# A fused Mamba, MLP and mixture-of-experts layer: later PSUM evacuations, table sessions and top-2 steps in a hand-ordered pipeline

## The chip, the cores and the metric

The kernel runs on one core of a Trainium2 chip. The metric is the time of one execution on the device, in microseconds; several executions were timed, and the median is quoted.

## What is computed

The input is a batch of 4 images of 256 channels and 64 by 64 pixels, read as 4 sequences of 4096 tokens. The layer is, cut to what matters:

```python
x_norm = layernorm(x_flat)                      # over 256 channels
xs = four chunks of 64 channels
xz = xs @ W_in.T                                # x half and z half, 128 channels each
xc = silu(causal depthwise conv of 4 taps over the x half + b_conv)
dt = softplus(dt part of xc @ W_xproj.T, times W_dt.T, + b_dt)
h_t = exp(dt * A) * h_(t-1) + dt * B_t * xc     # 128 channels, 16 states each
y = (sum over states of h_t * C_t + xc * D) * silu(z)
yn = layernorm(y @ W_outp.T); yn = gelu(yn @ W_fc1.T) @ W_fc2.T + skip * xs
o = silu(batchnorm(W_out of the four chunks)) ; x1 = x + o
tokens = layernorm(x1); top 2 of 8 experts by softmax(tokens @ router)
out = x1 + tokens + sum over e of combine[e] * (gelu(tokens @ w1[e] + b1[e]) @ w2[e] + b2[e])
```

## The kernel before

**Tiles, rounds, units.** The 16,384 tokens are 32 tiles of 512 tokens. One round of the loop `one(i)` does the recurrence of tile i for its four chunks (c0 to c3), and beside it the parts of neighbouring tiles that come before or after: the head's layer norm of tile i+1, the tail (out projection, router, experts) of tiles i-1 and i-2. A chunk has 128 channels times 16 states, which are 16 units of 128 rows. A unit u is: one exponential on ScalarE (L594, from `dd` in SBUF to one of the four PSUM banks of `pa`), one product on GpSimd (L956), one scan on VectorE (L808), and for each two units one weighting by C on VectorE (L777) and then reduction matmuls on TensorE (L388), four units at a time. `dd` is loaded by DMA with a broadcast from a scratch tensor in HBM (`spill`), eight units ahead.

**The order of the work is written by hand.** Each engine has its own program: for each chunk c and each unit u it issues the unit's own work, and then whatever other work an `if` puts into that unit. Engines run their programs in order; between them stand semaphores only. So a piece's place is a pair (engine, unit), and a piece that waits holds up all that is behind it on its engine.

**ScalarE** (program from L547) issues in unit u first, in even units, the copy of the last scan states (`save`, L584), which waits for the weighting of the two units before; then the exponential of unit u+2; then the copies out of PSUM and activations that belong to this unit; at the end of the unit a table session, where one is placed there (L696 to L714): a load of the gelu set, tanh for the gate (L707), for the tail (L704) or gelus (L589, L711), and a load of the exp and ln set. There are seven sessions in a round: c0 unit 11, c1 unit 7, c2 units 6 and 11, c3 units 6, 10 and 14 (`GATE_AT`, `FORWARD_AT`, `EARLY_GELU`, `LATE_GELU`, L36 to L39).

**TensorE** (from L378) issues projections into PSUM for ScalarE by `to_act` (L391) and for VectorE by `to_dve` (L399). For ScalarE there are two banks (`ga2`), used in turn in the order of the table `GA_ORDER` (L95). `ga_before` (L180) and `ga_free` say what that means:

```python
return count("ga_evac", i, GA_KEYS[at - 2]) if at >= 2 else ...
```

A piece waits until the piece two places before it has been evacuated. The pieces' names: X and Z are the two input projections (X with the convolution folded into four shifted matrices, 8 passes), B, C and DT the projections of the recurrence; outp, var and F the out projection, variance and first MLP matmul of the chunk pair; hmean, hvar, mean, tvar, wout the layer norms and the out projection of a whole tile; router and combT the routing; ("h", e, m) the half m of expert e's first layer, e 0 to 3 "early" in c2 and 4 to 7 "late" in c3, and ("bc", e) the broadcast of expert e's weight to all rows. In this document e0 to e7 without a bracket are the eight early blocks in order (expert 0 half 0, expert 0 half 1, and so on). A block is two matrices of 128 by 128; in float32 each is two passes of 512 columns.

In the kernel before, X and Z are made in unit 5 by TensorE and evacuated in unit 6 by ScalarE (L651 to L657), B and C in units 6 and 7 and one unit later; blocks of experts are evacuated one unit after their slot (`LATE_SLOTS`, `EARLY_SLOTS`, L33 and L35). In c2 and c3 the session of unit 6 follows the copies of X and Z.

**VectorE** (from L766) also does softplus steps in units 2 to 4, the gate (L819) in unit 13, the finish of an output half (`finish`, L794: c0 unit 13 before its scan, c2 unit 5), the weighing of experts 0 to 3 in c3 (L785, units 5, 6, 9, 10; it needs the expert's gelu and a broadcast in bank `gd`), the weighing of experts 4 to 7 in c0 (L814), and the 22 steps of the top-2 in c2 (`topk`, from L886), which wait in unit 8 for an exponential (`topk_exp`, L626) that ScalarE has in unit 7. In c1 it multiplies the head by its rstd in unit 8 (L875) and takes the tail's tanh in unit 9 (L853).

**SP** issues all DMAs, in order: for each unit it waits for the scan and loads the slot again; in unit 6 it writes the spill; the store of an output half stands in c2 ahead of that (L345) and after c0 (L360).

Of the kernel before, what the change touches and what calls it, by code (L numbers as in the profile page):

```python
# [9 lines left out]
ACT = mybir.ActivationFunctionType  # L10
AX_X = mybir.AxisListType.X

P = 128
# [21 lines left out]
EARLY_SLOTS = [2, 3, 4, 5, 6, 8, 9, 10]  # L35
GATE_AT = {0: 11, 1: 7, 2: 6, 3: 6}  # L36
FORWARD_AT = 11
EARLY_GELU = {(2, 6): (0, 1), (3, 6): (2, 3)}
LATE_GELU = {(3, 10): (4, 5), (3, 14): (6, 7)}  # L39
WEIGHT_SLOTS = [0, 2, 3, 5]  # L40
DOWN_SLOTS = [1, 2, 3, 4, 8, 9, 10, 11]
# [30 lines left out]
def prep_in(c):  # L72
# [23 lines left out]
            1: ["hmean", "wout0", "wout1", "X", "Z", "hvar", "B", "C", "mean", "DT", "tvar"],  # L96
            2: ["router", _early[0], "outp"] + _early[1:3] + ["var", _early[3], "X", "Z", _early[4], "B", "C"] + _early[5:] + _fc1 + ["combT", "DT"],
            3: _late[:5] + ["X", "Z", _late[5], "B", "C"] + _late[6:] + ["DT"]}
# [93 lines left out]
def build(nc, x, small, wx, taps, wz, wdtl, wdtr, wb, wc, wo, wf1, wf2, wout, w1, w2, b2, router,  # L192
          mean256, mean64, red, iota, sele, ident, spill, out):
    with ExitStack() as ctx:
# [121 lines left out]
        def _(sp):  # L316
# [3 lines left out]
            def one(i):  # L320
# [21 lines left out]
                for c in range(CH):  # L342
                    cn = (c + 1) % CH
                    for u in range(SLOTS):
                        if c == 2 and u == 6:  # L345
                            store(1)
# [4 lines left out]
                        if on(0, i):  # L351
                            sp.wait_ge(*after("scan", i, (c, u)))
                            load(c, u + SLOTS)
                    if on(prep(c), i):
# [16 lines left out]
        def _(pe):  # L371
# [6 lines left out]
            def one(i):  # L378
# [52 lines left out]
                for c in range(CH):  # L431
                    par, late, cx = (c + 1) % 2, on(LATE[c], i), (c + 2) % CH
                    for u in range(UNITS):
                        if on(0, i) and u in (6, 10, 14):
                            reduce(c, u // 4 - 1)
                        if late and c in (0, 2) and u == FORWARD_AT:
# [24 lines left out]
                        if late and c in (0, 2) and u == 3:  # L461
# [14 lines left out]
                        if c == 2 and on(1, i) and u == 13:  # L476

                            pe.wait_ge(*after("topk", i, TOPK_STEPS - 1))
                            pe.wait_ge(*ga_free(i, (2, "combT")))
                            for t in range(4):  # L480
                                ins = nc.tensor.transpose(transposed(ga2[ga_bank((2, "combT"))])[:, t * P:(t + 1) * P], c24[:, t, :], ident_s[:])
                            ins.then_inc(sem["ga_full"], 1)
# [8 lines left out]
                        if c == 1 and on(-1, i) and u == 0:  # L491
                            pe.wait_ge(*after("xt", i, 0))
                            to_act(c, "hmean", [(mean256_s[:], xn[:, k, :]) for k in range(KT)])
                        if c == 3 and on(1, i) and u in LATE_SLOTS:
                            late_piece(LATE_SLOTS.index(u))
# [6 lines left out]
                        if on(prep_in(c), i) and u == 5:  # L502
                            if c == 2:
                                pe.wait_ge(*after("xs", i, 0))
                            to_act(c, "X", [(wx_s[:, k, cx % 2, :], xs[:, cx // 2, k:k + T]) for k in range(KC)])
                            to_act(c, "Z", [(wz_s[:, cx % 2, :], xs_now[:, cx // 2, :])])
                        if c == 1 and on(-1, i) and u == 5:
# [5 lines left out]
                        if on(prep_in(c), i) and u == 14:  # L513
                            pe.wait_ge(*after("xc", i, c))
                            to_act(c, "DT", [(wdt_s[:], xcs[:, c % 2, :])])
                        if c == 1 and on(1, i) and u == 15:
# [18 lines left out]
        def _(act):  # L535
# [11 lines left out]
            def one(i):  # L547
# [48 lines left out]
                for c in range(CH):  # L596
                    par, late = (c + 1) % 2, on(LATE[c], i)
                    j, cx = i + (1 if c >= 2 else 0), (c + 2) % CH
                    for u in range(UNITS):
# [14 lines left out]
                        if late and c in (0, 2) and u == 4:  # L614
# [3 lines left out]
                        if late and c in (0, 2) and u == 6:  # L618
                            rstd(c, "var", "eps", "rstd")
                        if c == 2 and on(1, i) and u == 3:  # L620
# [15 lines left out]
                        if c == 3 and on(1, i) and u - 1 in LATE_SLOTS:  # L636
                            late_piece(LATE_SLOTS.index(u - 1))
                        if c == 2 and on(1, i) and u - 1 in EARLY_SLOTS:
# [414 lines left out]
```

## Time and profile before

| what | us |
|---|---|
| median of 3 executions | 6681.98 |
| lowest and highest | 6672.8 and 6692.47 |
| the profiled execution, its own time | 6690.01 |
| span of the profile of that execution | 6688.1 |
| mean granted clock of TensorE in it | 0.879 |

The profile is of one execution. Its engines are named PE (TensorE; PEld its weight loads), DVE (VectorE), ACT (ScalarE), POOL (GpSimd) and SP. A row of the timeline gives the start and the duration in us, the engine, the line of the kernel, what it writes and reads, how many instructions are merged in the row, and in brackets how long the engine stood before it and what ended that. Starts count from the begin of the span. The granted clock is a share of TensorE's 2.4 GHz. Successive instructions of one engine overlap a little, so that a row's end can lie some 0.1 us behind the next row's start.

### The profile page before, as it was taken

The numbers are of one execution on the slowest core, as the hardware profiler recorded it, in microseconds if no ns is written. First come the engines' busy times: TensorE is split into PE (matmuls) and PEld (weight loads), VectorE is DVE, ScalarE is ACT, GpSimd is POOL, SyncE is SP. The second block draws the span as 40 slices with busy tenths as digits, with TensorE's granted clock in tenths as the row PEclk, the third lists the DMA queues.
The fourth block names the chain that finished last, engine by engine and source line by source line (L and its number), as shares of the span: only waits on it lengthen the run. The fifth ranks groups of instructions, "written<-read, shape, count | busy, mean of one in ns | idle before, by whom it ended". The sixth has DMA issues, their size and how long they took to land.

```text
span 6688.1 us, 52487 instructions
## 1 busy us (share of the span) xinstructions
PE 5147.3 (77%) x13698; PEld 1811.4 (27%) x13698; DVE 5172.6 (77%) x5531; ACT 4179.1 (62%) x6801; POOL 3376.8 (50%) x2532
## 2 busy tenths in 40 slices
PE   4678777777777777877877777878777777787778
PEld 1122222222222222222222222222222222222223
DVE  5887788777877777887778788778877787877782
ACT  4666666666666666666665666666666666666664
POOL 3655455555555555555545555555555455554550
PEclk8788888888888888888888888888888888888899
DMA  6765666666666666666666666566666566666670
GB/s 182 221 183 177 178 189 186 183 181 179 183 182 187 182 176 178 187 186 183 179 179 187 179 188 181 175 179 187 188 185 178 173 190 181 189 181 175 182 199 21
DMA packets 365987, 1200.64 MB, mean 180 GB/s; under 512 B 69056, under 2 KB 70112, under 8 KB 365432
## 3 DMA queue, kind: packets, MB, share of 16 engines
q1 hardware_dynamic: 365688, 1197.29, 61.5%
q8 instruction: 110, 1.80, 0.1%
q14 instruction: 189, 1.55, 0.1%
HBM read 1113.13 MB, written 83.89 MB: 179 GB/s over the span
## 4 chain that ended last, share of the span: by engine, by line
PE 41%; DVE 23%; ACT 21%; issue 11%; DMA 2%; SPq 1%; POOL 0%; DVEq 0%; ACTq 0%; POOLq 0%
PE ga L396 30%; DVE pa L808 12%; PE gd L416 6%; DVE hy L777 4%; ACT L701 4%; ACT L714 3%; ACT pa L594 3%; ACT hc L589 3%; PE py L388 2%; ACT ge L707 2%; DMA dd<-spill 1%; DVE za L824 1%; DMA spill<-v 1%; DVE tn_s L862 1%; PE ga L473 1%
## 5 line engine op out<-in xcount | busy, mean ns | idle before, releaser
L956 POOL TENSOR_TENSOR dd<-dd,bs 128x512 f32<-128x512 f32 x2048 | 2728.1, 1342 | 2269.5 <-DMA dd<-spill 2144.8
L808 DVE TENSOR_TENSOR_SCAN pa<-pa,state,dd 128x512 f32<-128x512 f32 x2048 | 2584.7, 1279 | 596.8 <-ACT pa L594 581.9
L594 ACT ACTIVATE pa<-dd,small_s 128x512 f32<-128x512 f32 x2048 | 1387.0, 685 | 60.5 <-DMA dd<-spill 25.3
L777 DVE TENSOR_TENSOR hy<-pa,cs 128x1024 f32<-128x1024 f32 x1024 | 1246.5, 1217 | 18.7
L396 PE MATMUL ga<-tn_s,w_s 128*128 128x512 f32 x2048 | 1160.1, 700 | 37.3 <-ACT hc L572 17.9
L416 PE MATMUL gd<-hc,w_s 128*128 128x512 f32 x2048 | 1006.7, 624 | 24.6 <-DVE hc L814 24.6
L584 ACT ACTIVATE state<-pa 128x2 f32<-128x2 f32 x1024 | 169.7, 166 | 1111.8 <-DVE hy L777 1110.6
L388 PE MATMUL py<-hy,red_s 128*32 128x512 f32 x4096 | 604.2, 662 | 278.9 <-DVE hy L777 278.9
L396 PE MATMUL ga<-xs_s,wx_s 128*128 128x512 f32 x1024 | 613.9, 755 | 208.5 <-ACT gl L630 200.7
L396 PEld LDWEIGHTS ga<-tn_s,w_s 128*128 128x128 f32 x2048 | 418.3, 221 | 663.4 <-issue 518.9
L416 PEld LDWEIGHTS gd<-hc,w_s 128*128 128x128 f32 x2048 | 387.8, 199 | 634.3 <-issue 586.3
L396 PE MATMUL ga<-sq,mean_s 128*128 128x512 f32 x384 | 274.8, 838 | 311.8 <-ACT sq L617 178.6
L975 POOL TENSOR_TENSOR v<-v,xcs 128x512 f32<-128x512 f32 x128 | 162.1, 1266 | 610.9 <-DVE v L831 610.9
L396 PEld LDWEIGHTS ga<-xs_s,wx_s 128*128 128x128 f32 x1024 | 257.7, 256 | 593.1 <-issue 357.9
L396 PE MATMUL ga<-xcs,wc_s 128*128 128x512 f32 x256 | 187.7, 824 | 220.0 <-ACT gl L574 127.1
L396 PE MATMUL ga<-yn_s,wf_s 128*128 128x512 f32 x512 | 254.7, 615 | 74.2 <-ACT gl L711 68.2
L578 ACT ACTIVATE hc<-ga,small_s 128x512 f32<-128x512 f32 x256 | 174.5, 682 | 202.9 <-PE ga L396 202.2
L572 ACT ACTIVATE hc<-ga,small_s 128x512 f32<-128x512 f32 x256 | 173.9, 679 | 201.7 <-PE ga L396 198.6
L714 ACT ACT_TABLE_LOAD x230 | 295.1, 1283 | 4.0
L701 ACT ACT_TABLE_LOAD x230 | 295.1, 1283 | 4.0
L654 ACT ACTIVATE za<-ga,small_s 128x512 f32<-128x512 f32 x128 | 87.9, 687 | 325.9 <-PE ga L396 325.9
L970 POOL TENSOR_TENSOR zs_s<-za,ge 128x512 f32<-128x512 f32 x128 | 174.3, 1361 | 187.0 <-DVE yg_s L835 130.6
(131 smaller groups left out, 5861.8 us busy)
## 6 DMA issues: line engine op xcount, KB each, us to landing
dd<-spill SPq DMA_DIRECT2D x2048, 384.0 KB, 4.2
dd<-spill SPq DMA_DIRECT2D x2048, 128.0 KB, 4.7
spill<-v SPq DMA_DIRECT2D x128, 512.0 KB
xn_s<-in_x SPq DMA_DIRECT2D x32, 512.0 KB, 8.1
x_s<-in_x SPq DMA_DIRECT2D x32, 512.0 KB, 6.2
out_y<-fin_s SPq DMA_DIRECT2D x64, 256.0 KB, 4.2
w_s<-in_w SPq DMA_DIRECT2D x2, 2048.0 KB
hy<-in_taps SPq DMA_DIRECT2D x1, 256.0 KB
```

The source lines that it names most:

```text
L388: ins = mm(py[32 * q:32 * q + 32, :], red_s[:, k, :], hy[:, n % RING, :], start=False, stop=(k == 3))
L396: ins = mm(bank_[:], w, r, start=(k == 0), stop=(k == len(pieces) - 1))
L416: ins = mm(gd[:], w2_s[:, e, k, m * P:m * P + P], hc[:, e, k, :], start=False, stop=(n == 15))
L578: f(hc[:, e, m, :], full(2, _early[n]), ACT.Identity, bias=col("moe_b1", 2 * e + m)).then_inc(sem["ga_evac"], 1)
L589: f(hc[:, e, :, :], hc[:, e, :, :], ACT.Gelu).then_inc(sem[done], 1)
L594: f(pa[:, u % 4, :], dd[:, u % SLOTS, 0, :], ACT.Exp, scale=col("A", group(u)[2])).then_inc(sem["exp"], 1)
L701: act.preload_act_table_set("gelu_and_others")
L714: act.preload_act_table_set("natural_log_exp_and_others")
L777: tt(hy[:, at:at + 2, :], pa[:, 2 * j % 4:2 * j % 4 + 2, :], cs[:, c % 2, :].unsqueeze(1).to_broadcast([P, 2, T]), ALU.mult).then_inc(sem[ ...
L808: nc.vector.tensor_tensor_scan(pa[:, u % 4, :], pa[:, u % 4, :], dd[:, u % SLOTS, 1, :], state_at(n if i % PER_IMAGE else None), ALU.mult, ...
L956: tt(at, at, bs[:, c % 2, :], ALU.mult).then_inc(sem["bx"], 1)
L970: tt(zs[:, par, :], zc, ge[:, 0, :], ALU.mult).then_inc(sem["zg"], 1)
```

## The change

On ScalarE, X and Z are evacuated in unit 7, B in 8 and C in 9, and blocks of experts two units after TensorE's slot, where it was one. On TensorE, X and Z are issued ahead of the block of unit 5, and in c2 unit 5 has no block any more (`EARLY_SLOTS`); outp goes from unit 3 to 2, the head's variance from 5 to 6, the combine transposes from c2 unit 13 to 15 (copied by ScalarE in c3 unit 0). Outp is copied one unit earlier and its rstd is made one unit later, in unit 7; the head's rstd goes from unit 6 to 8. Sessions go from c2 units 6 and 11 to 8 and 12, and from c3 units 6 and 10 to 7 and 11; the others stay. The top-2 steps from the one that waits for the exponential on are two units later or closer together (units 10 to 14). VectorE's finish in c2 goes from unit 5 to 7, with the store behind the loads of that half chunk on SP's queue, and the head's multiplication goes from unit 8 to 10. In c0 the last four pieces of the down projection go one unit up. GpSimd's product for the layer norm goes from unit 7 to 8. VectorE waits additionally for the broadcast of a late expert's weight. The order in `GA_ORDER` follows.

The diff, of the further top-2 steps only the first:

```diff
--- before.py
+++ after.py
...
-EARLY_SLOTS = [2, 3, 4, 5, 6, 8, 9, 10]
-GATE_AT = {0: 11, 1: 7, 2: 6, 3: 6}
-FORWARD_AT = 11
-EARLY_GELU = {(2, 6): (0, 1), (3, 6): (2, 3)}
-LATE_GELU = {(3, 10): (4, 5), (3, 14): (6, 7)}
+EARLY_SLOTS = [2, 3, 4, 6, 7, 8, 9, 10]
+GATE_AT = {0: 11, 1: 7, 2: 8, 3: 7}
+FORWARD_AT = {0: 11, 2: 12}
+EARLY_GELU = {(2, 8): (0, 1), (3, 7): (2, 3)}
+LATE_GELU = {(3, 11): (4, 5), (3, 14): (6, 7)}
...
-DOWN_SLOTS = [1, 2, 3, 4, 8, 9, 10, 11]
+DOWN_SLOTS = [1, 2, 3, 4, 7, 8, 9, 10]
...
-            1: ["hmean", "wout0", "wout1", "X", "Z", "hvar", "B", "C", "mean", "DT", "tvar"],
-            2: ["router", _early[0], "outp"] + _early[1:3] + ["var", _early[3], "X", "Z", _early[4], "B", "C"] + _early[5:] + _fc1 + ["combT", "DT"],
-            3: _late[:5] + ["X", "Z", _late[5], "B", "C"] + _late[6:] + ["DT"]}
+            1: ["hmean", "wout0", "wout1", "X", "Z", "B", "hvar", "C", "mean", "DT", "tvar"],
+            2: ["outp", "router"] + _early[:3] + ["var", "X", "Z", _early[3], "B", _early[4], "C"] + _early[5:] + _fc1 + ["DT", "combT"],
+            3: _late[:4] + ["X", "Z"] + _late[4:6] + ["B", "C"] + _late[6:] + ["DT"]}
...
-                        if c == 2 and u == 6:
-                            store(1)
...
+                    if c == 2:
+                        store(1)
...
-                        if late and c in (0, 2) and u == FORWARD_AT:
+                        if late and c in (0, 2) and u == 11:
...
-                        if late and c in (0, 2) and u == 3:
+                        if late and c in (0, 2) and u == 2:
...
-                        if c == 2 and on(1, i) and u == 13:
-                            pe.wait_ge(*after("topk", i, TOPK_STEPS - 1))
-                            pe.wait_ge(*ga_free(i, (2, "combT")))
-                            for t in range(4):
-                                ins = nc.tensor.transpose(transposed(ga2[ga_bank((2, "combT"))])[:, t * P:(t + 1) * P], c24[:, t, :], ident_s[:])
-                            ins.then_inc(sem["ga_full"], 1)
...
+                        if on(prep_in(c), i) and u == 5:
+                            if c == 2:
+                                pe.wait_ge(*after("xs", i, 0))
+                            to_act(c, "X", [(wx_s[:, k, cx % 2, :], xs[:, cx // 2, k:k + T]) for k in range(KC)])
+                            to_act(c, "Z", [(wz_s[:, cx % 2, :], xs_now[:, cx // 2, :])])
...
                         if on(prep(c), i) and u == 7:
...
-                        if on(prep_in(c), i) and u == 5:
-                            if c == 2:
-                                pe.wait_ge(*after("xs", i, 0))
-                            to_act(c, "X", [(wx_s[:, k, cx % 2, :], xs[:, cx // 2, k:k + T]) for k in range(KC)])
-                            to_act(c, "Z", [(wz_s[:, cx % 2, :], xs_now[:, cx // 2, :])])
-                        if c == 1 and on(-1, i) and u == 5:
+                        if c == 1 and on(-1, i) and u == 6:
...
+                        if c == 2 and on(1, i) and u == 15:
+                            pe.wait_ge(*after("topk", i, TOPK_STEPS - 1))
+                            pe.wait_ge(*ga_free(i, (2, "combT")))
+                            for t in range(4):
+                                ins = nc.tensor.transpose(transposed(ga2[ga_bank((2, "combT"))])[:, t * P:(t + 1) * P], c24[:, t, :], ident_s[:])
+                            ins.then_inc(sem["ga_full"], 1)
...
-                        if late and c in (0, 2) and u == 4:
+                        if late and c in (0, 2) and u == 3:
...
-                        if late and c in (0, 2) and u == 6:
+                        if late and c in (0, 2) and u == 7:
...
+                        if u == 7 and on(prep_in(c), i):
+                            x_in = full(c, "X")
+                            act.wait_ge(*after("dt", i, c))
+                            f(acc, x_in, ACT.Identity, bias=col("b_conv")).then_inc(sem["ga_evac"], 1)
+                            z_in = full(c, "Z")
+                            act.wait_ge(*after("zs", i, c))
+                            f(zc, z_in, ACT.Copy).then_inc(sem["ga_evac"], 1)
...
-                        if c == 3 and on(1, i) and u - 1 in LATE_SLOTS:
-                            late_piece(LATE_SLOTS.index(u - 1))
-                        if c == 2 and on(1, i) and u - 1 in EARLY_SLOTS:
-                            early_piece(EARLY_SLOTS.index(u - 1))
+                        if c == 3 and on(1, i) and u - 2 in LATE_SLOTS:
+                            late_piece(LATE_SLOTS.index(u - 2))
+                        if c == 2 and on(1, i) and u - 2 in EARLY_SLOTS:
+                            early_piece(EARLY_SLOTS.index(u - 2))
...
-                            if u == 7:
+                            if u == 8:
...
-                            if u == 8:
+                            if u == 9:
...
-                        if u == 6 and on(prep_in(c), i):
-                            x_in = full(c, "X")
-                            act.wait_ge(*after("dt", i, c))
-                            f(acc, x_in, ACT.Identity, bias=col("b_conv")).then_inc(sem["ga_evac"], 1)
-                            z_in = full(c, "Z")
-                            act.wait_ge(*after("zs", i, c))
-                            f(zc, z_in, ACT.Copy).then_inc(sem["ga_evac"], 1)
...
-                        if c == 2 and on(1, i) and u == 14:
+                        if c == 3 and on(1, i) and u == 0:
...
-                        if c == 1 and on(-1, i) and u == 6:
+                        if c == 1 and on(-1, i) and u == 8:
...
-                        if late and c in (0, 2) and u == 9:
+                        if late and c in (0, 2) and u == 10:
...
-                        gates, forward = on(prep_in(c), i) and u == GATE_AT[c], late and c in (0, 2) and u == FORWARD_AT
+                        gates, forward = on(prep_in(c), i) and u == GATE_AT[c], late and u == FORWARD_AT.get(c)
...
                             dve.wait_ge(*after("late_gelu", i, e, back=1))
+                            dve.wait_ge(*after("ga_evac", i, (3, ("bc", e, 0)), back=1))
...
-                        if c == 2 and on(2, i) and u == 5:
+                        if c == 2 and on(2, i) and u == 7:
...
-                            if u == 8:
+                            if u == 10:
...
-                if (u, last) == (8, 0):
+                if (u, last) == (10, 0):
...
-                        if late and c in (0, 2) and u == 7:
+                        if late and c in (0, 2) and u == 8:
...
```

## Rows read from the trace of the kernel before

**Rows 1.** The page, part 1: busy us, share of the span, instructions.
```profile
PE 5147.3 (77%) x13698; PEld 1811.4 (27%) x13698; DVE 5172.6 (77%) x5531; ACT 4179.1 (62%) x6801; POOL 3376.8 (50%) x2532
```

**Rows 2.** Windows c0 to c3: length; busy PE, PEld, DVE, ACT, POOL; clock, DMA, GB/s.
```profile
3093.90:3140.10 46.20, 34.83 (x100) 12.07 (x100) 39.82 (x36) 29.56 (x50) 27.05 (x21) 0.93 0.81 216
3140.10:3188.20 48.10, 34.22 (x84) 11.77 (x85) 41.96 (x41) 29.34 (x49) 25.38 (x20) 0.82 0.64 192
3188.20:3245.15 56.95, 50.61 (x150) 19.46 (x148) 39.66 (x60) 37.02 (x63) 28.97 (x22) 0.94 0.56 160
3245.15:3298.60 53.45, 40.60 (x96) 13.21 (x96) 38.76 (x41) 33.98 (x53) 23.69 (x19) 0.84 0.57 169
```

**Rows 3.** VectorE's waits, 25 rounds: total us, times, longest.
```profile
DVE pa L808 <- ACT pa L594: 456.8, 160, 9.3
```

**Rows 4.** VectorE's timeline: start, us, engine, line, operation; idle before and releaser.
```profile
3132.99 0.69 DVE L794 TENSOR_TENSOR fin_s<-fin_s,gd 128x512 f32<-128x512 f32 x1 [4.14 <-PE gd L416]
...
3165.79 1.29 DVE L875 TENSOR_TENSOR xn_s<-xn_s,rs 128x512 f32<-128x512 f32 x2 [3.23 <-ACT rs L557]
...
3170.32 1.34 DVE L853 SCALAR_TENSOR_TENSOR gl<-gl 128x1024 f32<-128x1024 f32 x1 [2.03 <-ACT gl L704]
...
3173.47 1.29 DVE L808 TENSOR_TENSOR_SCAN pa<-pa,state,dd 128x512 f32<-128x512 f32 x1 [0.68 <-ACT pa L594]
...
3224.02 0.17 DVE L914 TENSOR_SCALAR pr<-pr 128x4 f32<-128x4 f32 x1 [9.01 <-ACT pr L626]
...
3229.07 1.29 DVE L808 TENSOR_TENSOR_SCAN pa<-pa,state,dd 128x512 f32<-128x512 f32 x1
...
3241.51 2.47 DVE L808 TENSOR_TENSOR_SCAN pa<-pa,state,dd 128x512 f32<-128x512 f32 x2 [5.09 <-ACT pa L594]
...
3244.01 1.22 DVE L777 TENSOR_TENSOR hy<-pa,cs 128x1024 f32<-128x1024 f32 x1
...
3276.93 1.29 DVE L808 TENSOR_TENSOR_SCAN pa<-pa,state,dd 128x512 f32<-128x512 f32 x1 [9.30 <-ACT pa L594]
...
3280.11 1.28 DVE L785 TENSOR_TENSOR hc<-hc,gd 128x512 f32<-128x512 f32 x2 [1.89 <-PE gd L403]
...
3292.03 1.29 DVE L808 TENSOR_TENSOR_SCAN pa<-pa,state,dd 128x512 f32<-128x512 f32 x1 [3.01 <-ACT pa L594]
```

**Rows 5.** ScalarE's timeline: sessions of c0 and c2, X in c1, e7 in c2.
```profile
3127.13 1.28 ACT L701 ACT_TABLE_LOAD   x1
...
3134.34 1.30 ACT L594 ACTIVATE pa<-dd,small_s 128x512 f32<-128x512 f32 x2
...
3161.59 0.69 ACT L654 ACTIVATE za<-ga,small_s 128x512 f32<-128x512 f32 x1 [2.92 <-PE ga L396]
...
3217.62 1.28 ACT L701 ACT_TABLE_LOAD   x1
...
3218.91 1.06 ACT L707 ACTIVATE ge<-za 128x1024 f32<-128x1024 f32 x1
...
3223.17 0.69 ACT L594 ACTIVATE pa<-dd,small_s 128x512 f32<-128x512 f32 x1
...
3233.82 0.69 ACT L578 ACTIVATE hc<-ga,small_s 128x512 f32<-128x512 f32 x1 [1.26 <-PE ga L396]
```

**Rows 6.** TensorE's timeline: X in c1, Z in c2, C and a block in c3.
```profile
3155.11 6.44 PE L396 MATMUL ga<-xs_s,wx_s 128*128 128x512 f32 x8 [6.84 <-ACT gl L630]
...
3215.95 1.02 PE L396 MATMUL ga<-xs_s,wz_s 128*128 128x512 f32 x2
...
3277.47 2.07 PE L396 MATMUL ga<-xcs,wc_s 128*128 128x512 f32 x2 [4.24 <-ACT gl L574]
...
3280.01 3.72 PE L396 MATMUL ga<-tn_s,w_s 128*128 128x512 f32 x4
```

**Rows 7.** Windows behind two gaps of TensorE: length, busy, granted clock, DMA, GB/s.
```profile
3224.60:3231.00 6.40, 6.38 (x14) 0.73 0.39 117
3277.40:3283.60 6.20, 6.13 (x7) 0.50 0.26 85
```

More of the change, by code:

```diff
@@ L911, in topk @@
                         mark(tt(cmp[:, k, :, :], iota_s[:], ixf[:, :, k:k + 1].to_broadcast([P, 4, NE]), ALU.is_equal))
-                if (u, last) == (8, 0):
+                if (u, last) == (10, 0):
                     dve.wait_ge(*after("topk_exp", i, 0))
                     mark(ts(pr[:, 2, :], pr[:, 1, :], 1.0, None, ALU.add))
-                if (u, last) == (8, 1):
+                if (u, last) == (10, 1):
                     done(12)
                     mark(nc.vector.reciprocal(pr[:, 2, :], pr[:, 2, :]))
-                if (u, last) == (9, 0):
+                if (u, last) == (11, 0):
                     done(13)
@@ L921, in topk @@
                     mark(tt(cmp[:, 0, :, :], cmp[:, 0, :, :], pr[:, 2, :].unsqueeze(2).to_broadcast([P, 4, NE]), ALU.mult))
-                if (u, last) == (10, 0):
+                if (u, last) == (11, 1):
                     done(14)
                     mark(tt(cmp[:, 1, :, :], cmp[:, 1, :, :], pr[:, 3, :].unsqueeze(2).to_broadcast([P, 4, NE]), ALU.mult))
-                if (u, last) == (10, 1):
+                if (u, last) == (12, 0):
                     done(16)
                     mark(tt(comb[:], cmp[:, 0, :, :], cmp[:, 1, :, :], ALU.add))
-                if (u, last) == (11, 0):
+                if (u, last) == (12, 1):
                     done(17)
                     mark(nc.vector.tensor_copy(c24[:, :, 0:NE], comb[:]))
-                if (u, last) == (12, 0):
+                if (u, last) == (13, 0):
                     done(18)
                     mark(tt(comb[:], comb[:], c24[:, :, 0:NE], ALU.subtract))
-                if (u, last) == (12, 1):
+                if (u, last) == (13, 1):
                     done(19)
                     mark(nc.vector.tensor_copy(c24[:, :, NE:2 * NE], comb[:]))
-                if (u, last) == (13, 0):
+                if (u, last) == (14, 0):
                     done(20)
```

## The prediction

> **What bounds the kernel now.** The page comes first: TensorE and VectorE are each busy 77% of the span, ScalarE 62%, GpSimd 50% [rows 1]. No engine is full, so the time lies in waits between engines, and the next view is the busy time by stage. One round of the loop handles four chunks c0 to c3, and the four rows [rows 2] add up to 204.70 us; 32 tiles of that are 6550 of the 6688.1 us. VectorE works 39 to 42 us in every chunk, yet c2 lasts 56.95 and c3 53.45, so these two lose most. VectorE's waits over 25 rounds then name the biggest releaser, the exponential of L594 [rows 3]. VectorE's timeline shows where: 4.14 us for the down projection at the end of c0, 3.23 for the head's rstd and 2.03 for the tanh in c1, 9.01 for the top-2's exponential and 5.09 for an exponential in c2, 9.30, 1.89 and 3.01 in c3 [rows 4]. The same places come back in every round that I read.
>
> The reader is to see one pattern. ScalarE makes the exponentials at most two units ahead of the scans, in order with its other work. When a table session stands in its queue (load, gate, gelus, load: 3217.62 to 3223.17, 5.55 us [rows 5]), or when it stands before a projection that TensorE hasn't finished (2.92 us for X in c1 [rows 5]), VectorE uses up its two units and stops. In c2 and c3 both come one behind the other.
>
> **The change, part by part.** Prices: a scan 1.23 (half of 2.47), a weighting 1.22 [rows 4], an exponential or a copy out of PSUM 0.69 [rows 5]. A block of two matrices took 3.72 on TensorE and C 2.07 [rows 6] where the granted clock was 0.50 [rows 7]; at full clock they are put at half of that, 1.9 and 1.0, as Z with 1.02 shows [rows 6]. After a shorter gap a stretch had 0.73 [rows 7]. No instruction is added or dropped; VectorE gets one wait more, and seven table sessions a round stay seven. So the sum is of waits alone, stage by stage, in the round shown. All places below are estimates from these rows.
>
> What bounds every part: the projections share two PSUM banks. TensorE's piece k waits until ScalarE has emptied piece k-2, so an evacuation two units later also holds TensorE back.
>
> **c0.** The down projection is finished at slot 10 and so ahead of the fc1 matmuls; the 4.14 [rows 4] go. What is late next is the session in unit 11, which this wait covered: 3127.13 to 3134.34, 7.2 us [rows 5], against about 3.7 of VectorE work that it has in hand (scans 12 and 13, a weighting): 3.5 come back. Moreover Z now needs the variance's bank, which is emptied only in unit 7; TensorE stands some 7 us, then does Z and the diagonal at half clock, B comes late, and exponential 11 stands behind B: 1.0 more. Before, this stretch waited 4.14 and some 1.0 in short ones. Gain 0.7; with a warm TensorE up to 3.0, with every piece cold -0.5.
>
> **c1.** The head's rstd goes from unit 6 to 8 and its use from 8 to 10: the 3.23 [rows 4] go. X isn't earlier, since its start hangs on the evacuation of wout0 in unit 4, where it stays: it ends at 3161.5 as before (3155.11 plus 6.44 [rows 6]). X and Z out by 3163.0, load and tanh by 3165.4; VectorE is there at 3163.7, so 1.7 of the 2.03 stay. The session is over at 3167.7, exponential 10 at 3168.5, 0.6 after VectorE needs it. From 5.94 (with the 0.68 at 3173.47, which comes in about half the rounds) to 2.3: gain 3.5, between 3.0 and 4.2.
>
> **c2.** X and Z go ahead of block e3, so Z ends not at 3216.97 but 1.9 earlier, 3215.1 [rows 6]. ScalarE copies Z to 3215.7 and makes exponential 10. TensorE does the diagonal and the first reductions (2.0) and e3 (1.9), 3219.0; e3 and B are out at 3220.6, only now the session starts: 3226.1, exponential 11 at 3226.8. VectorE, with top-2's exponential no longer in its way until unit 10, has long done scans 8 to 10 and waits 8.4 us. Scan 11 starts at 3226.8 instead of 3229.07 [rows 4]: 2.3 won of the 9.01. But e5's bank is freed by e4's copy behind that session, at 3227.4; TensorE has then stood for 4.7 us. The nearest row is the 4.24 us gap in c3, after which it ran at half clock [rows 6, 7]. So e5 takes 3.7, e6 1.9, a reduction 1.0, e7 1.9: 3236.0, where e7's copy came at 3233.82 before [rows 5]. From that copy to the next exponential it was 7.0; now that is exponential 15 (the session is in unit 12, behind 14), at 3243.5 with its own time. Scan and weighting end the chunk at 3245.9 against 3245.2 [rows 4]. Loss 0.7; bounds +1.1 (no cold block) and -2.6 (e5, e6 cold).
>
> **c3.** X and Z go ahead of one block (1.9 to 3.7), but that block and its copy (0.7) now stand between Z and the session, and the block ahead is released later: session over 0.9 earlier. VectorE no longer waits for exponential 9 (9.30) but, one unit on, for the weighing of expert 2: TensorE's C needs a bank that ScalarE empties in unit 8, behind the session, and the broadcast for expert 2 is queued behind C. Same chain as behind the 1.89 now, so weighing starts 0.9 earlier than 3280.11 [rows 4]. The session of unit 10 goes to 11, where VectorE has 6.7 us in hand against 5.3: the 3.01 go but for 0.3. Gain 3.6, between 1.5 and 4.9. The last session (unit 14) waits for a block whose bank is freed one unit later: it starts 1.4 later, and scan 1 of the next c0 pays. Loss 1.4, between 0.7 and 2.0.
>
> **At nothing:** the output store goes on SP's queue past the spill and two loads; it has the eight units until GpSimd's sum in unit 12 wants it, and the loads behind it wait for scan 8 anyway. The finish in c2 two units later waits for a projection done 3 us before. The combine transposes and their copies (1.2 us of ScalarE) go into c3's unit 0, behind exponential 2; without that cover c3 loses 1.2. The layer norm product on GpSimd waits for an rstd one unit later, with the drives of four later units behind it: scans need them 8 us on. VectorE's new wait is for a copy made five units earlier.
>
> **Sum:** 0.7 + 3.5 - 0.7 + 3.6 - 1.4 = 5.7 us a round, 32 rounds 182 us. From the profiled execution's 6690.0 that is 6508; that execution lies 8 over the median 6682, so 6500 for the median.
>
> One price can be set beside a page. The load in c2 takes 1.28 and the tanh starts 1.29 after it [rows 5]. The Trainium skill, ScalarE: Activation LUTs, What ACT_TABLE_LOAD costs, adds a drain of some 1.38 us to each switch; by it the three sessions that now decide would each be 2.8 longer, an estimate of 8.3 a round. The trace shows no such gap, and the sum stays.
>
> **Rivals.**
> (1) The lag works as meant: TensorE stays warm, only the upper bounds hold: 3.0 + 4.2 + 1.1 + 4.9 - 0.7 = 12.5 a round, 400 us, 6282. For it: half of ScalarE's idle time is waits for TensorE that a lag removes. Against: gaps of 4.7 and 7 us, longer than the 4.24 that brought half clock [rows 6, 7]. Chance 0.14.
> (2) The change doesn't do what it says: with two banks TensorE just waits where ScalarE did, c3 and c0 win nothing, c1 alone stands: 3.5 - 0.7 - 1.4 = 1.4 a round, 6637, or nothing at all. For it: X in c1 isn't earlier. Against: sessions do move behind the exponentials. Chance 0.12.
> (3) Slower: in c2, gaps behind two sessions pull TensorE's clock down for the chunk. It works 50.61 us there at 0.94 [rows 2]; at the 0.73 of the stretch after a gap [rows 7] the same work is 65.2, 8.2 more than the chunk lasts. The rest of the sum wins 6.4, so it is 1.8 a round slower, 6740. It decides from a clock of c2 below 0.75. Against: the first half of the chunk has its work without a gap. Chance 0.11. The Trainium skill, TensorE: Matmul & The Clock Gate, What's actually happening, has the throttled state as the default that activity releases; the rows at 0.50 agree.
> (4) The drain above comes with the moved sessions: 8.3 - 5.7 = 2.6 a round, 6765. No session read shows it: 0.01.
>
> **Numbers.** The forecast, 2 to 9.5 us a round (6378 to 6618), has 0.62. A measurement tells 0.3% (20 us) from no change; of rival 2 0.05 lies above that, 0.07 within. Faster 0.62 + 0.14 + 0.05 = 0.81, same 0.07, slower 0.12. The range leaves out the far end of rival 1 and all of the slower ones: 6330 to 6655.
>
> **Right or wrong.** Right: no wait of VectorE at the finish of c0, none for the top-2's exponential; instead some 8 us for exponential 11 in c2, some 10 for the weighing of expert 2 in c3, one of 3 to 4 at unit 14 of c0; c1 about 44.6 long, c3 about 50; TensorE at half clock at Z in c0 and at e5 in c2. The forecast is wrong if the 8 us in c2 or the 10 in c3 don't show (then faster), or if c2 is over 60 us (then slower).

## The result, and the profile after

The changed kernel takes 6605.87 us (median of 4 runs, 6601.23 to 6612.82), the kernel before 6680.31 (4 runs in all): a ratio of 0.9888, 95% interval 0.9870 to 0.9906. The profiled execution took 6609.47 us, its span is 6607.6. The forecast was 6500 in a range of 6330 to 6655, so the sign and the range held, and the gain is 74 us where 182 were forecast. The c1 term of the sum is the one that failed.

Part 1 of the page after the change (busy us, share of the span, instructions):

```profile
PE 5082.0 (77%) x13698; PEld 1768.6 (27%) x13698; DVE 5207.4 (79%) x5531; ACT 4186.7 (63%) x6801; POOL 3375.6 (51%) x2532
```

The same instructions as in [rows 1], but VectorE is busy 34.8 us longer, 1.1 a round: some of its operations got dearer, and others cheaper, without anything being added. The four chunks of one round (c2, c3, c0, c1; columns as in [rows 2]):

```profile
3148.32:3206.51 58.19, 51.52 (x150) 19.90 (x148) 38.96 (x60) 36.74 (x61) 29.43 (x22) 0.92 0.55 163
3206.51:3256.06 49.55, 36.22 (x94) 11.75 (x94) 39.33 (x41) 32.71 (x53) 21.49 (x17) 0.86 0.58 175
3256.06:3302.95 46.89, 35.20 (x106) 12.16 (x102) 40.32 (x36) 31.59 (x52) 26.22 (x19) 0.93 0.73 207
3302.95:3352.19 49.24, 34.30 (x84) 11.60 (x85) 44.55 (x41) 29.33 (x49) 29.29 (x21) 0.83 0.66 193
```

Against [rows 2], c3 is some 4 us shorter, and c1 isn't shorter at all; VectorE's busy time there rose from 41.96 to 44.55. One round scatters by a us, so the terms are measured by means over 24 or 25 rounds, each chunk taken from the start of the last weighting of the chunk before to the start of its own last one, worked out from VectorE's timeline:

| chunk, us | before | after | gain forecast | gain measured |
|---|---|---|---|---|
| c0, with the hand-off from c3 | 46.36 | 47.65 | -0.7 (0.7 and -1.4) | -1.3 |
| c1 | 48.19 | 47.99 | 3.5 | 0.2 |
| c2 | 57.27 | 56.66 | -0.7 | 0.6 |
| c3 | 52.97 | 49.96 | 3.6 | 3.0 |
| sum | 204.79 | 202.26 | 5.7 | 2.5 |

2.5 us times 32 rounds is 80; the medians fell by 74. VectorE's waits by releaser, 1000 to 6120 us (25 rounds; total us, times, longest):

```profile
DVE pa L807 <- ACT pa L593: 503.6, 157, 6.9
DVE hc L784 <- PE gd L403: 274.5, 26, 11.2
DVE hy L776 <- PE py L388: 81.2, 50, 1.9
DVE tn_s L862 <- ACT rs L560: 44.2, 25, 3.4
DVE gl L853 <- ACT gl L703: 35.4, 25, 2.0
DVE yg_s L835 <- PE py L388: 31.5, 25, 2.4
```

From the same list of the kernel before (1000 to 6100 us, 25 rounds):

```profile
DVE pr L914 <- ACT pr L626: 225.3, 25, 9.0
DVE xn_s L875 <- ACT rs L557: 78.9, 25, 3.5
DVE hc L785 <- PE gd L403: 52.6, 46, 1.9
```

The top-2's exponential (L914) and the head's rstd (L875) are gone from the list. The weighing of experts takes the second place (52.6 before, 274.5 now); two rows are new, the weighting that waits for a reduction (81.2) and the centring of the tail, L862, that waits for the mean (44.2). Where they stand, in VectorE's timeline of the same round:

```profile
3153.19 0.69 DVE L835 TENSOR_TENSOR yg_s<-zs_s,py 128x512 f32<-128x512 f32 x1 [2.41 <-PE py L388]
...
3177.37 1.23 DVE L776 TENSOR_TENSOR hy<-pa,cs 128x1024 f32<-128x1024 f32 x1 [1.67 <-PE py L388]
...
3187.01 1.29 DVE L807 TENSOR_TENSOR_SCAN pa<-pa,state,dd 128x512 f32<-128x512 f32 x1 [6.93 <-ACT pa L593]
...
3240.55 1.28 DVE L784 TENSOR_TENSOR hc<-hc,gd 128x512 f32<-128x512 f32 x2 [9.67 <-PE gd L403]
...
3261.02 1.29 DVE L807 TENSOR_TENSOR_SCAN pa<-pa,state,dd 128x512 f32<-128x512 f32 x1 [1.98 <-ACT pa L593]
...
3292.43 0.69 DVE L793 TENSOR_TENSOR fin_s<-fin_s,gd 128x512 f32<-128x512 f32 x1 [0.46 <-PE gd L416]
3299.31 2.47 DVE L807 TENSOR_TENSOR_SCAN pa<-pa,state,dd 128x512 f32<-128x512 f32 x2 [3.28 <-ACT pa L593]
...
3330.05 1.23 DVE L853 SCALAR_TENSOR_TENSOR gl<-gl 128x1024 f32<-128x1024 f32 x1 [1.79 <-ACT gl L703]
...
3334.41 1.21 DVE L857 TENSOR_TENSOR x_s<-x_s,gl 128x1024 f32<-128x1024 f32 x1
3335.66 3.29 DVE L875 TENSOR_TENSOR xn_s<-xn_s,rs 128x512 f32<-128x512 f32 x2
...
3346.21 1.29 DVE L862 TENSOR_TENSOR tn_s<-x_s,rs 128x512 f32<-128x512 f32 x2 [1.84 <-ACT rs L560]
```

The signs of c0, c2 and c3 are there: 6.93 for exponential 11, 9.67 for expert 2's weighing, 0.46 instead of 4.14 at the finish, 3.28 at unit 14 of c0. What the prediction didn't have stands in the last rows, in c1. The product L875 has no wait any more ([rows 4] show 3.23), but takes 3.29 us instead of 1.29. GpSimd's timeline in c1, four products without such a neighbour and then four beside L857 and L875:

```profile
3321.04 4.95 POOL L956 TENSOR_TENSOR dd<-dd,bs 128x512 f32<-128x512 f32 x4
...
3334.54 6.89 POOL L956 TENSOR_TENSOR dd<-dd,bs 128x512 f32<-128x512 f32 x4 [0.23 <-DMA dd<-spill]
```

Both engines lengthen together, by 2.00 and by 1.94 us. The Trainium skill, SBUF — State Buffer, SBUF: two separate sides, has VectorE and GpSimd lock a shared port pair for a whole instruction, against each other, when VectorE reads two SBUF operands; the two durations agree with that. All pairs of L875 in the traces of four kernels (before, after, and c1_old and head11 below; 32 each) show the same: the 65 that lie beside no GpSimd instruction took 1.27 to 1.30 us, the 55 that lie beside one for more than half of their time 1.66 to 3.43. The kernel before shows the higher price too, in its c1 and on the same shapes, beside two GpSimd products:

```profile
3146.49 3.42 DVE L870 TENSOR_TENSOR xn_s<-xn_s,rs 128x512 f32<-128x512 f32 x2
```

TensorE's timeline of the same c1 shows the other miss:

```profile
3329.77 1.88 PE L396 MATMUL ga<-sq,mean_s 128*128 128x512 f32 x4
3334.45 1.13 PE L396 MATMUL ga<-xcs,wc_s 128*128 128x512 f32 x2 [2.80 <-ACT bs L654]
3335.50 2.00 PE L411 MATMUL gd<-combTf,b_s 24*128 24x512 f32 x2
3337.43 2.08 PE L416 MATMUL gd<-hc,w_s 128*128 128x512 f32 x2
3339.43 1.94 PE L388 MATMUL py<-hy,red_s 128*32 128x512 f32 x8
3341.30 2.53 PE L416 MATMUL gd<-hc,w_s 128*128 128x512 f32 x4
3343.66 1.88 PE L396 MATMUL ga<-x_s,mean_s 128*128 128x512 f32 x4
```

In the new order of `GA_ORDER` B stands two places ahead of C, so C waits for B's copy, and that copy now comes behind ScalarE's session of unit 7. TensorE stands 2.80 us, and three pieces then take 2.00, 2.08 and 1.94, some 1.1 each elsewhere. The granted clock (windows; columns as in [rows 2]):

```profile
3334.45:3335.50 1.05, 1.05 (x2) 0.29 (x3) 1.05 (x2) 1.02 (x2) 0.96 (x1) 1.00 0.85 246
3335.50:3341.30 5.80, 5.80 (x13) 1.13 (x13) 5.71 (x5) 3.29 (x7) 5.71 (x4) 0.51 0.59 162
```

C still ran at 2.4 GHz; behind it the clock was 1.2. The mean is queued behind these pieces and starts at 3343.66, 8 us after VectorE's sum for it is done (L857, the row ahead of L875), and VectorE waits 1.84 for it. Before, TensorE waited for that sum.

Over the rounds, VectorE's waits in c1 fell from 5.46 to 3.98 us, 1.5 instead of some 3.6, and its own operations there rose from 40.05 to 41.25: L875 is 2.0 longer, L853, L857 and L862 are 1.2 shorter together. That leaves 0.3 us of the gain.

### The profile page after: what moved, and what is told of

Its sections match the earlier page's. It is cut to its first block, busy times and chain, and to the rows that moved or that the text cites. A ratio compares the mean times of both kernels' runs of the same rounds, so it can differ in the third digit from the quotient of the medians.

```text
span 6607.6 us, 52615 instructions
## 1 busy us (share of the span) xinstructions
PE 5082.0 (77%) x13698; PEld 1768.6 (27%) x13698; DVE 5207.4 (79%) x5531; ACT 4186.7 (63%) x6801; POOL 3375.6 (51%) x2532
## 4 chain that ended last, share of the span: by engine, by line
PE 43%; ACT 23%; DVE 19%; issue 11%; DMA 3%; SPq 1%; POOL 1%; DVEq 0%; ACTq 0%; POOLq 0%
PE ga L396 28%; DVE pa L807 9%; PE gd L416 8%; ACT L700 4%; ACT L713 4%; DVE hy L776 4%; ACT pa L593 4%; ACT hc L588 3%; PE py L388 3%; DMA dd<-spill 2%; DVE za L824 2%; ACT ge L706 1%; ACT hc L571 1%; PE py L385 1%; PE ga L473 1%
## 5 line engine op out<-in xcount | busy, mean ns | idle before, releaser
L396 PE MATMUL ga<-tn_s,w_s 128*128 128x512 f32 x2048 | 1132.4, 689 | 354.1 <-ACT hc L571 180.3
L396 PE MATMUL ga<-xs_s,wx_s 128*128 128x512 f32 x1024 | 574.8, 713 | 233.5 <-ACT gl L636 224.9
L388 PE MATMUL py<-hy,red_s 128*32 128x512 f32 x4096 | 621.7, 683 | 146.9 <-DVE hy L776 146.9
L784 DVE TENSOR_TENSOR hc<-hc,gd 128x512 f32<-128x512 f32 x256 | 162.2, 673 | 336.8 <-PE gd L403 332.4
L396 PEld LDWEIGHTS ga<-xs_s,wx_s 128*128 128x128 f32 x1024 | 227.5, 232 | 564.0 <-issue 304.6
L396 PE MATMUL ga<-xs_s,wz_s 128*128 128x512 f32 x256 | 163.5, 725 | 259.5 <-ACT rs L554 254.0
L396 PE MATMUL ga<-xcs,wc_s 128*128 128x512 f32 x256 | 167.8, 744 | 226.5 <-ACT gl L573 136.0
L577 ACT ACTIVATE hc<-ga,small_s 128x512 f32<-128x512 f32 x256 | 175.1, 684 | 248.6 <-PE ga L396 248.2
L396 PE MATMUL ga<-sq,mean_s 128*128 128x512 f32 x384 | 204.4, 644 | 88.0 <-ACT sq L692 78.7
```

Of the source, the lines that this page charges most:

```text
L388: ins = mm(py[32 * q:32 * q + 32, :], red_s[:, k, :], hy[:, n % RING, :], start=False, stop=(k == 3))
L396: ins = mm(bank_[:], w, r, start=(k == 0), stop=(k == len(pieces) - 1))
L577: f(hc[:, e, m, :], full(2, _early[n]), ACT.Identity, bias=col("moe_b1", 2 * e + m)).then_inc(sem["ga_evac"], 1)
```

## The experiments

All are the changed kernel with the edit shown; each ratio is to the kernel before, over 5 rounds. For comparison: the change itself is at 0.9888, and 0.0048 is one us a round.

**c1 alone undone** (`c1_old`): hvar, its rstd, the head's product and the copies of X, Z, B and C go back to the places and the order of before, in c1 only.

```diff
-1: [..., "X", "Z", "B", "hvar", "C", "mean", ...]
+1: [..., "X", "Z", "hvar", "B", "C", "mean", ...]
-c == 1 and on(-1, i) and u == 8:    # rstd of the head
+c == 1 and on(-1, i) and u == 6:
-if u == 10:                          # product of the head
+if u == 8:
```

> The changed kernel with chunk c1 alone put back: X and Z evacuated in unit 6, B in 7, C in 8, the head's rstd in unit 6 and its product in unit 8, hvar ahead of B in the order of banks. If c1 saves 3.5 us a round, as the prediction's sum has it, this costs 112 us: 6718, ratio to the kernel before 1.005. If the saving is eaten up inside c1 (the stage lasted 47.99 us a round after the change and 48.19 before), it is worth 0.2 a round: 6606 to 6620, ratio 0.988 to 0.991.

Measured 0.9958 (0.9945 to 0.9972), 6653.74 us. The edits of c1 are worth 48 us, 1.5 a round: neither the 3.5 of the sum nor the 0.2 of the table. c1 itself is as long with them as without (47.99, 47.97); what they win is in c2, which is 58.13 without them and 56.66 with them, nearly all of it at the wait of L835 for the last reduction of c1 (2.65 and 1.33). So c2's own edits lost 0.9 against before, about what the sum had (0.7).

**C two units later in c1** (`c1_C9`): its bank is then free when TensorE comes to it.

```diff
-if on(prep(c), i) and u == 7:        # C on TensorE
+if on(prep(c), i) and u == (9 if c == 1 else 7):
```

> The changed kernel with one edit: in c1 TensorE issues C in unit 9, behind two pieces of the down projection, so that it has work while C's bank waits for B's copy behind the session. If the gap at C drops TensorE's clock, and the bias, the down pieces and the reduction at half clock make the tail's mean late, VectorE's wait of 1.8 us for the centred tail goes: 1.2 to 1.8 us a round, 6548 to 6568, ratio 0.980 to 0.983. If the mean is late for another reason: 6606, 0.989.

Measured 0.9886 (0.9871 to 0.9901): nothing, where 1.2 to 1.8 us a round were expected. The wait for the mean goes (1.74 to 0.00 a round) and c1 falls to 46.33, but c2 rises from 56.66 to 58.85. TensorE's timeline at the end of c1, and VectorE's L835:

```profile
3151.96 3.78 PE L396 MATMUL ga<-sq,mean_s 128*128 128x512 f32 x4 [3.23 <-ACT sq L692]
3155.53 2.54 PE L416 MATMUL gd<-hc,w_s 128*128 128x512 f32 x4
3158.00 1.06 PE L388 MATMUL py<-hy,red_s 128*32 128x512 f32 x8
```

```profile
3159.13 0.69 DVE L835 TENSOR_TENSOR yg_s<-zs_s,py 128x512 f32<-128x512 f32 x1 [3.13 <-PE py L388]
```

TensorE, now early, stands 3.23 us for the squares, does the variance at half clock, then a down projection, and only then the reduction that L835 wants; that wait is 3.24 on the mean, 2 more than in the changed kernel. The won time is taken back by TensorE's queue.

**Two down projections ahead of the tail's variance** (`down_tvar`), and **both together** (`C9_down`):

```diff
-DOWN_1 = [8, 9, 10, 11, 12]
+DOWN_1 = [8, 9, 10, 11, 12, 14, 15]
```

> The changed kernel with one edit: the two pieces of the down projection that stand between the tail's variance and c1's last reductions go ahead of the variance, into TensorE's gap of 2.1 us there. If TensorE's queue from that variance to X and Z of c2, which has no gap, sets c2's session, the round is shorter by up to these two pieces: 1 to 1.9 us, 6545 to 6575, ratio 0.979 to 0.984. If c2 hangs on ScalarE or VectorE: 6600 to 6612, 0.988 to 0.990.

> The changed kernel with C of c1 in TensorE's unit 9 (which alone gave nothing, 0.9886: c1 was 1.7 shorter, and c2 2.2 longer) and the two down pieces ahead of the tail's variance. If that gain was lost to a gap of 3.2 us ahead of the variance and the half clock in it (3.78 for the variance against 1.98), the pieces fill the gap and it shows now: 2.5 to 4 us a round, 6478 to 6526, ratio 0.970 to 0.977. If it was lost to something else: as without C's move, 6545 to 6612.

Measured 0.9812 (0.9790 to 0.9834) and 0.9783 (0.9761 to 0.9805). The work fills TensorE's gap, the reduction is next behind the variance, and L835's wait goes from 1.33 to 0.00 a round (0.87 with C in unit 9, where L862's also is 0.00). So the order of TensorE's queue at the end of c1 held back 47 us. For both together 2.5 to 4 us a round were expected, and that missed: C's place gives 10 us more by the medians, 0.3 a round, and the intervals of the two overlap. The wait for the mean is gone, but VectorE's own operations in c1 then take 42.19 us instead of 41.33, L862 alone 0.75 more, and 0.8 of L835's wait is back.

**The head's product one unit later** (`head11`):

```diff
-if u == 10:                          # product of the head
+if u == 11:
```

> Only the head's product in c1 goes on from unit 10 to unit 11. Theory (the pair takes 3.29 us instead of 1.29 in unit 10 because GpSimd's products run at the same time): in unit 11 the pair takes 1.3 to 2.0, and as TensorE's queue to c2 decides, the time stays within 0.5 us a round: 6590 to 6622, ratio 0.986 to 0.991. Rival (the pair is slow because of its own operands, which another engine has just written or read): it still takes about 3.3, same time.

Measured 0.9917 (0.9899 to 0.9935). L875 in the groups of VectorE by form (busy us, mean ns of one | idle before, releasers), in c1_old (unit 8), after (unit 10), head11 (unit 11):

```profile
L875 DVE TENSOR_TENSOR xn_s<-xn_s,rs 128x512 f32<-128x512 f32 x64 | 43.0, 713 | 89.7 <-ACT rs L556 89.7
```

```profile
L875 DVE TENSOR_TENSOR xn_s<-xn_s,rs 128x512 f32<-128x512 f32 x64 | 101.9, 1630 | 7.7 <-ACT rs L556 7.3
```

```profile
L875 DVE TENSOR_TENSOR xn_s<-xn_s,rs 128x512 f32<-128x512 f32 x64 | 68.6, 1110 | 6.2 <-ACT rs L556 6.2
```

The same product on the same operands costs 713, 1630 or 1110 ns by its place alone, so the operands aren't the reason; where it lies against GpSimd's products is, as the 65 and 55 pairs above have it. The pair takes 2.2 us, a little over the expected 1.3 to 2.0. It won nothing: the time is at the edge of what was expected, waits for exponential 10 and the mean being 0.8 a round longer. A unit still later wasn't tried: there the tail writes the tile that this product reads.

**Top-2 steps back in unit 8** (`topk8`):

```diff
-if (u, last) == (10, 0):             # and (10, 1)
+if (u, last) == (8, 0):              # and (8, 1)
```

> Only the two top-2 steps that wait for the top-2's exponential go back from unit 10 to unit 8 of c2. Theory (the session behind B is what VectorE waits for; the steps only decide where the wait stands): the wait moves from exponential 11 back to the top-2 step, some 6 to 9 us there and under 2 at exponential 11, and the time stays within 0.3% or grows by at most 2 us a round: 6600 to 6670, ratio 0.988 to 0.998. Rival (the steps' move is what took the 9 us away): c2 3 us longer or more, 6700, ratio 1.003.

Measured 0.9890 (0.9873 to 0.9907): no difference from the change. The 9.01 us [rows 4] don't come back, nor the 6 to 9 that were expected at the step: it waits 1.67, and exponential 11 keeps its 6.70. The session's move took that wait away, the steps' move nothing.

**The first session of c2 in unit 9** (`c2_s9`), **that of c3 in unit 8** (`c3_s8`):

```diff
-GATE_AT = {0: 11, 1: 7, 2: 8, 3: 7}  # and EARLY_GELU (2, 8), (3, 7)
+GATE_AT = {0: 11, 1: 7, 2: 9, 3: 7}  # c2_s9, with EARLY_GELU (2, 9)
+GATE_AT = {0: 11, 1: 7, 2: 8, 3: 8}  # c3_s8, with EARLY_GELU (3, 8)
```

> The changed kernel with one edit: the first session of c2 in unit 9 and not 8, behind exponential 11 and the copies of e4 and C, so that e5 and e6 run on TensorE during the session. If the gap of 4.8 us at e5 and the half clock behind it delay e7 and the second session, as the prediction's step for c2 says, 1.5 to 2.5 us a round come back: 6526 to 6558, ratio 0.977 to 0.981. If only the number of ScalarE's instructions counts, nothing: 6600 to 6612, 0.988 to 0.990.

> The changed kernel with one edit: the session of c3's unit 7 in unit 8, behind the copies of the fifth expert's broadcast and of B, so that TensorE's C and the blocks behind it have their banks before the session. If the wait for the weighing of expert 2 (10.5 us) and the two blocks at half clock behind it come from C's bank being emptied behind the session, the weighing starts at the end of the gelu some 3.7 earlier, and the blocks for the next session are ready: 3 to 4 us a round, 6478 to 6510, ratio 0.970 to 0.974. If the session itself sets it, it starts 2.5 later and costs: 6606 to 6690, 0.989 to 1.001.

Measured 0.9770 (0.9746 to 0.9795) and 0.9816 (0.9794 to 0.9837): 79 and 42 us better than the change. The first is at the edge of what was expected, the second, 1.3 a round, is under half of the 3 to 4 expected: c3 is 1.6 shorter, but c2 0.7 longer. TensorE in the changed kernel and in c2_s9, behind the session of c2:

```profile
3187.63 5.97 PE L396 MATMUL ga<-tn_s,w_s 128*128 128x512 f32 x8 [4.79 <-ACT hc L577]
```

```profile
3162.67 3.70 PE L396 MATMUL ga<-tn_s,w_s 128*128 128x512 f32 x8
3166.30 1.06 PE L388 MATMUL py<-hy,red_s 128*32 128x512 f32 x8
3170.52 3.10 PE L396 MATMUL ga<-tn_s,w_s 128*128 128x512 f32 x4 [3.15 <-ACT hc L577]
```

In unit 8 the session stands ahead of e4's copy; TensorE's gap of 4.79 and the cold blocks behind it (at half clock) are what the prediction had for e5 (4.7 and 5.6). One unit on, e4 and C have been copied, e5 and e6 go through without a gap, and the gap that is left is shorter. VectorE's wait for exponential 11 falls from 6.83 to 1.05 a round, that for the next two rises from 1.57 to 5.66; c2 is 54.28 instead of 56.66. In c3 the session behind one more copy frees the bank of C ahead of it: expert 2 waits 7.21 us for its own gelu, no longer 10.55 for TensorE.

**The second session of c3 back in unit 10** (`c3_s10`):

```diff
-LATE_GELU = {(3, 11): (4, 5), (3, 14): (6, 7)}
+LATE_GELU = {(3, 10): (4, 5), (3, 14): (6, 7)}
```

> Only the second session of c3 goes back from unit 11 to unit 10. Theory of the prediction (in unit 10 the session lies right ahead of an exponential that VectorE has no stock for, in unit 11 VectorE has a unit more in hand): the wait for exponential 13 in c3 comes back with 2 to 3 us a round, 6670 to 6700, ratio 0.998 to 1.003. Rival (what was won in c3 comes from the first session alone): within 20 us of the changed kernel, ratio 0.986 to 0.992.

Measured 1.0190 (1.0171 to 1.0209), 6807.98 us: slower than before, and 202 us behind the change. Both expectations missed. The wait for exponential 13, which should have come back with 2 to 3, is 0.83 a round; but scan 1 of the next c0 waits 7.90 instead of 2.08. TensorE and VectorE in c3_s10:

```profile
3350.01 3.50 PE L396 MATMUL ga<-tn_s,w_s 128*128 128x512 f32 x4 [3.16 <-ACT hc L571]
```

```profile
3364.27 1.29 DVE L807 TENSOR_TENSOR_SCAN pa<-pa,state,dd 128x512 f32<-128x512 f32 x1 [5.93 <-ACT pa L593]
```

The session now stands ahead of a late copy, TensorE waits 3.16 us for the bank and does the next block at half clock. The last session (unit 14), which needs that chain's end, starts 18.96 us after expert 2's weighing (3358.93 and 3339.97), in the changed kernel 15.13 (3255.68 and 3240.55).

**The broadcasts of experts 2 and 3 a unit earlier** (`c3_bc`), **the layer norm's rstd of c0 in unit 6** (`c0_rstd6`):

```diff
-if c == 3 and on(1, i) and u + 1 in WEIGH_SLOTS:
+if c == 3 and on(1, i) and u in (4, 5, 7, 8):
```
```diff
-if late and c in (0, 2) and u == 7:
+if late and c in (0, 2) and u == (6 if c == 0 else 7):
```

> The changed kernel with one edit: in c3 TensorE issues the broadcasts for experts 2 and 3 one unit earlier (units 7 and 8), ahead of C and of the next block. If VectorE's wait of 10.5 us for the weighing of expert 2 is the queue behind C, whose bank is emptied behind the session, the weighing starts at the end of the gelu, and exponential 10 is next: 3 to 3.5 us a round, 6494 to 6510, ratio 0.972 to 0.975. If the gelus of the session set it: 6600 to 6606, 0.988 to 0.989.

> The changed kernel with one edit: in c0 the rstd goes back from unit 7 to 6, so that Z's bank is free one unit before Z is wanted. If the gap of 8.3 us of TensorE ahead of Z sets the end of c0 (Z and the diagonal at half clock, B late, the weighting waiting 1.6 for the first reductions), it gains 2 to 4 us a round: 6480 to 6540, ratio 0.970 to 0.979. If the session in unit 11 sets it anyway, the wait for exponential 14 grows by what is saved: 6590 to 6606, 0.986 to 0.989.

Measured 0.9873 (0.9858 to 0.9888) and 0.9866 (0.9851 to 0.9881), 8 and 10 us by the medians, where 3 to 3.5 and 2 to 4 us a round were expected; both intervals overlap that of the change. Expert 2 then waits 4.30 instead of 10.55, but expert 3 1.70, a scan behind it 0.67 and one at the end of the chunk 3.04; this points to the late blocks behind C, and no run moved them alone. In c0 the new wait of the weighting falls from 1.59 to 0.50 and c0 by 0.95, and c1 is 0.86 longer: VectorE's waits in c1 add up to the same 3.98, but its own operations take 42.12 us instead of 41.25, the pairs L870 and L862 0.3 more each.

**Five edits together** (`comb`): the two of C9_down, c2_s9, c3_s8 and c0_rstd6.

> Five edits together: C of c1 in unit 9 with two down pieces ahead of the tail variance, the layer norm's rstd of c0 in unit 6 again, the first session of c2 in unit 9, that of c3 in unit 8. Theory (each takes away a wait of its own stage, and the stages hand on little): the times won one by one add up, 57 + 79 + 42 + 10 = 188 us off 6606, so 6418, ratio 0.961. Rival (VectorE's waits in one chunk stand in for each other, as expert 2's did when the broadcast was moved up): half of that, 6510, ratio 0.975, no better than the session of c2 alone.

Measured 6400.69 us, 0.9581 (0.9561 to 0.9601). The gains add up: 205 us off the change where the single ones sum to 188 (of these, the 10 of c0_rstd6 and C's 10 aren't clear of noise by themselves). VectorE's waits in it, 1000 to 6000 us:

```profile
DVE pa L807 <- ACT pa L593: 476.9, 189, 6.0
DVE hc L784 <- ACT hc L588: 184.2, 25, 8.1
```

No wait for the mean is on that list, and expert 2 waits for a gelu, not for TensorE. It is the fastest kernel of the study.

## Why the prediction missed its size

- **c1, +3.5: the step that failed.** The two waits that it removes did go (3.15 to 0.00 and 2.03 to 1.42), and exponential 10 came about as late as forecast (0.80 for 0.6; before it was 0.26 on the mean, and the sum took the 0.68 of one round). But the step priced the moved product at its old 1.29, and it took 3.29 beside GpSimd; and of TensorE's pieces it followed X alone, where the new order of the banks put C behind the session, the clock at half and the mean 1.74 a round late. Together 3.7, about what the two waits gave. The bank rule was stated in the prediction, and applied in c0, c2 and c3, not in c1's own line of the diff. Taking away one of the two alone gives no time back (0.9886 for C, 0.9917 for the product one unit on, which halved the excess): behind them stands TensorE's queue at the end of c1, which the step didn't follow either, and where two moved pieces are worth 47 us (down_tvar). What c1's edits do win, 1.5, is collected in c2 (c1_old).
- **c2, -0.7:** its own edits lost 0.9, by the mechanism that was forecast. The session now delays exponential 11 (6.83 for about 8), TensorE stands 4.79 (4.7 forecast) and e5 and e6 take 5.97 (5.6). One wait wasn't priced: the weighting for a reduction, queued behind X and Z, 1.66.
- **c3, +3.6:** 3.0, within its bounds. Expert 2 for exponential 9 came as put (10.55 for about 10), and the 3.01 went. That the second session's move from unit 10 to 11 is worth 2.7 us there was the wrong price: with the later copies it is worth 6.3 a round, and the place is scan 1 of the next c0.
- **Hand-off, -1.4:** scan 1's wait rose by 1.1 (0.94 to 2.08).
- **c0, +0.7:** the finish's 4.14 went to 0.48 and unit 14's 3.5 came with 3.16, but TensorE stands 8.33 ahead of Z for some 7, and the weighting waits 1.59 for a reduction behind the cold Z, which the sum had only as 1.0 at exponential 11. With the hand-off the chunk lost 1.3 for 0.7.
- **Rivals:** that TensorE stays warm (1) is refuted by the gaps of 4.79 and 8.33 us and the half clock behind them; two banks doing nothing but c1 (2) turned out the other way about, c3 won and c1 didn't; c2's clock was 0.92, far from the 0.75 of (3). Of (4) there is no trace: the session of c2 loads in 1.28, and its tanh starts 1.29 after the load did (3180.73 and 3182.02).

## What to carry to other kernels

Where projections share a few banks in a fixed order, read for every piece whose copy frees its bank and what stands ahead of that copy; a table session there cost a gap of TensorE and then half clock in c1, c2 and c3 here, so it belongs behind the copies that TensorE waits for. The place of one session, one unit on or back, was worth 79 us in c2 and 202 in c3. Two waits of one engine removed in a chunk aren't a gain until the next queue, here TensorE's at the chunk's end, has been followed to its own end. An operation that is moved can change its price by what runs beside it.

## What the hardware showed unexpectedly

VectorE's products of two SBUF operands and GpSimd's lengthened each other: a pair from 1.29 to 3.29 us, four products from 4.95 to 6.89. A gap of 2.80 us was followed by half clock, though in the round shown the first piece behind it still ran at full; the prediction took half clock from a gap of 4.24. The 2.80 us stand ahead of C in each of 25 rounds, and a matmul of the piece behind C, L411, took 0.88 to 1.03 us in every round; in the kernel before, and in c1_old, where C has no such gap ahead of it, it took 0.56.
